# A graph network's last stage: the third-weight product made feature-major and turned back

**Profiler page.** The page is one execution under the profiler, slowest core; times in us unless marked ns, Lnnn a source line. Parts: engine busy times, 40 slices in busy tenths (PEclk is TensorE's granted clock), DMA queues, the critical chain, the costliest instruction groups (busy, mean ns, idle before and its releaser), DMA issues. The chain is left out here.

```text
span 1328.9 us, 27950 instructions
## 1 busy us (share of the span) xinstructions
PE 1234.7 (93%) x9524; PEld 1027.4 (77%) x9524; DVE 1028.7 (77%) x2412; ACT 961.9 (72%) x1873; POOL 360.1 (27%) x650
## 2 busy tenths in 40 slices
PE   6999999999999999999668899999999688899997
PEld 6799889988987998899466777777777533688886
DVE  3778777867786787778547899999999767788886
ACT  5876687577757766876445899999899677577775
POOL 0111121112111111211102433434433300455554
PEclk9999999999999999999888899999999889899999
DMA  3000100100010001000000000000000000132232
GB/s 127 1 1 17 33 0 1 33 17 0 1 48 1 1 17 33 0 1 17 20 1 1 26 25 24 32 24 24 24 24 24 32 16 0 56 95 88 86 95 72
DMA packets 19998, 37.89 MB, mean 29 GB/s; under 512 B 3280, under 2 KB 5328, under 8 KB 19792
## 3 DMA queue, kind: packets, MB, share of 16 engines
q1 hardware_dynamic: 19920, 36.86, 8.5%
HBM read 20.08 MB, written 16.78 MB: 28 GB/s over the span
## 5 line engine op out<-in xcount | busy, mean ns | idle before, releaser
L851 ACT ACTIVATE early_scratch<-banks,consts 128x256 f32<-128x256 f32 (+2 forms) x624 | 309.9, 565 | 112.9 <-PE banks L410 104.4
L408 PE MATMUL banks<-early_rounded 128*128 128x256 f32 (+2 forms) x1040 | 343.6, 330 | 32.8 <-DVE early_rounded L1048 28.9
L409 PE MATMUL banks<-early_rounded 128*128 128x256 f32 (+2 forms) x1040 | 339.9, 327 | 0.0
L410 PE MATMUL banks<-early_rounded 128*128 128x256 f32 (+2 forms) x1040 | 339.6, 327 | 0.0
L408 PEld LDWEIGHTS banks<-early_rounded 128*128 128x128 f32 x1040 | 198.2, 191 | 52.4 <-issue 17.5
L695 POOL CAST early_rounded<-early_scratch 128x512 fp32r<-128x512 f32 (+2 forms) x160 | 89.8, 574 | 492.1 <-DVE early_scratch L1043 492.1
L410 PEld LDWEIGHTS banks<-early_rounded 128*128 128x128 f32 x1040 | 198.3, 191 | 13.2
L409 PEld LDWEIGHTS banks<-early_rounded 128*128 128x128 f32 x1040 | 197.9, 190 | 12.7
L807 ACT ACTIVATE attention_scratch<-banks 128x512 f32<-128x512 f32 x256 | 139.0, 604 | 30.9 <-PE banks L1466 18.6
L858 ACT ACTIVATE early_scratch<-early_scratch 128x512 f32<-128x512 f32 (+2 forms) x176 | 86.6, 518 | 54.8 <-DVE early_scratch L1034 44.6
L1043 DVE TENSOR_TENSOR early_scratch<-early_scratch 128x512 f32<-128x512 f32 (+2 forms) x176 | 92.2, 543 | 43.8 <-ACT early_scratch L858 39.6
(11 more groups left out here) (155 smaller groups left out, 2311.2 us busy)
## 6 DMA issues: line engine op xcount, KB each, us to landing
early_scratch<-in_x_dram SPq DMA_DIRECT2D x16, 512.0 KB, 3.6
x_away<-attention_scratch SPq DMA_DIRECT2D x32, 256.0 KB, 2.0
late_scratch<-x_away SPq DMA_DIRECT2D x32, 256.0 KB, 2.7
out_dram<-late_scratch SPq DMA_DIRECT2D x32, 256.0 KB, 2.0
x_all<-in_WihT_dram SPq DMA_DIRECT2D x1, 1024.0 KB, 7.7
x_all<-in_WhhT_dram SPq DMA_DIRECT2D x1, 768.0 KB, 9.8
wqkv<-in_Wqkv_dram SPq DMA_DIRECT2D x1, 192.0 KB, 6.8
kept_scratch<-in_W_dram SPq DMA_DIRECT2D x1, 192.0 KB, 2.4
```

What stands on the lines that cost most here:

```text
L408: pe.matmul(out, wt[0], mv[0], start=start, stop=False)
L409: pe.matmul(out, wt[1], mv[0], start=False, stop=False)
L410: return pe.matmul(out, wt[0], mv[1], start=False, stop=stop)
L851: nc.scalar.activation(gate_f[lane][gate][:, 0:cols], bank(bank_set("lstm", n, unit), gate)[:, 0:cols], ACT.Tanh if gate == G else ACT.Sig ...
```

**Starting point.**

- time, median of 3 (lowest to highest): 1330.62 us (1330.23 to 1334.01)
- time of the profiled execution: 1330.62 us
- its span, first to last instruction: 1328.9 us
- mean granted TensorE clock: 0.977
- TensorE matmul busy: 1234.7 us (93%)
- VectorE busy: 1028.7 us (77%)
- ScalarE busy: 961.9 us (72%)
- GpSimd busy: 360.1 us (27%)

**Computes.**

```python
def _L3_gnn_ref(x, W, adj, bias):      # W is 3 x 128 x 128
    adj_0 = jnp.diag(jnp.diagonal(adj))
    adj_1 = jnp.triu(adj, k=1)
    adj_2 = jnp.tril(adj, k=-1)
    h = jnp.einsum('bjf,kfo->kbjo', x, W)
    out = (jnp.einsum('ij,bjo->bio', adj_0, h[0]) + jnp.einsum('ij,bjo->bio', adj_1, h[1])
           + jnp.einsum('ij,bjo->bio', adj_2, h[2]))
    return out + bias[None, None, :]
...
    x = _layernorm(x + _L0_gnn_ref(...)); x = _layernorm(x + _L1_gnn_ref(...))
    x = _layernorm(x + _L2_gnn_ref(...))
    x = _layernorm(x + _L3_gnn_ref(x, L3_gnn_W, adj, L3_gnn_bias))
```

**Patch.** The product with W3 changes its operands' roles: W3's three 128 x 128 blocks are the stationary operands and the mixes of all four batches the moving one, three products of 512 columns into bank 1, so that the result comes out with features on the partitions. It waits for all four copies of the mixes. ScalarE copies the result to SBUF and adds the bias there (a column of one value for each partition), TensorE turns it back with four transposes into bank 6, and VectorE adds x3. GpSimd's bias addition and its four buffers go. The orders of a round change on TensorE and ScalarE: on TensorE the W3 product comes first and the new transposes stand between the adjacency products and z's transposes; on ScalarE the last norm comes first, then the new copy.

```diff
--- before.py
+++ after.py
@@ -276,6 +276,7 @@
 
         c = Area(consts)
         ident = c.take(P)
+        out_bias = c.take(1)
         lstm_bias = c.take(SKIPS * 4)
         bias_parts = c.take(2 * SKIPS * 4)
         minus_half = c.take(2 * LB)
@@ -338,12 +339,11 @@
 
         kept_r = Area(sb("kept_rounded", 4 * GC + 2 * 2 * P, F32R))
         w1_r = pair(kept_r, 2 * P)
-        assert kept_r.whole.shape[1] + 15 * P <= (LANES - 1) * 4 * LC
-        kept = Area(sb("kept_scratch", 15 * P + GROUPS * 18))
+        assert kept_r.whole.shape[1] + 14 * P <= (LANES - 1) * 4 * LC
+        kept = Area(sb("kept_scratch", 14 * P + GROUPS * 18))
         raw2 = {"w1": kept.take(2 * P), "w2": kept.take(2 * P), "w3": kept.take(3 * P), "hatT": kept.take(P),
                 "adjk": kept.take(3 * P)}
         nadj, nadjT, diag = kept.take(P), kept.take(P), kept.take(P)
-        out_bias = kept.take(P)
         splits2 = [("w1", w1_r)]
         bn1_stats = kept.take(GROUPS * 2 * 6)
         bn2_stats = kept.take(GROUPS * 6)
@@ -363,11 +363,10 @@
         mid.close()
 
 
-        f3 = Area(sb("late_scratch", 24 * GC))
+        f3 = Area(sb("late_scratch", 21 * GC))
         first_all = sb("first_all", B * P)
         mix_f = [f3.take(GB * 3 * P) for _ in range(2)]
-        z_f = f3.take(GC)
-        rest_f = [f3.take(GC) for _ in range(4)]
+        z_f, oT_f = f3.take(GC), f3.take(GC)
         y3 = [f3.take(GC) for _ in range(2)]
         y4 = [f3.take(GC) for _ in range(2)]
         x3_f = [f3.take(GC) for _ in range(4)]
@@ -556,7 +555,7 @@
         z_scaled, z_turned, y3_made, y4_made = sem("z_scaled"), sem("z_turned"), sem("y3_made"), sem("y4_made")
         late_work, late_var, late_rstd, shift4 = sem("late_work"), sem("late_var"), sem("late_rstd"), sem("shift4")
         x3_kept, mixed, mixes_kept = sem("x3_kept"), sem("mixed"), sem("mixes_kept")
-        w3_sums, biased = sem("w3_sums"), sem("biased")
+        w3_sums, w3_kept, o_turned = sem("w3_sums"), sem("w3_kept"), sem("o_turned")
         x2_stored, x2_loaded = sem("x2_stored"), [sem(f"x2_loaded_{u}") for u in range(2)]
         out_ready, out_stored = sem("out_ready"), [sem(f"out_stored_{u}") for u in range(2)]
 
@@ -626,7 +625,7 @@
                 sp.wait_ge(gate_sums[lane], units_of(lane) * NGATE)
             for dst, src in ((raw2["w1"], W1T), (raw2["w2"], W2T), (raw2["w3"], W3), (nadj, adj), (nadjT, adjT)):
                 sp.dma_start(dst, src).then_inc(late_weights_in, 16)
-            sp.dma_start(out_bias, bias3.unsqueeze(0).broadcast_to([P, P])).then_inc(late_weights_in, 16)
+            sp.dma_start(out_bias, bias3.unsqueeze(1)).then_inc(late_weights_in, 16)
             for j, v in enumerate((b1, g1, be1)):
                 sp.dma_start(bn_cols[:, 2 * j:2 * j + 2], v).then_inc(late_weights_in, 16)
             for j, v in enumerate((b2, g2, be2)):
@@ -710,9 +709,8 @@
             def mix_masks():
                 pool.wait_ge(late_weights_in, 16 * LATE)
                 for k, (comp, sign) in enumerate(((ALU.is_equal, 1), (ALU.is_gt, 1), (ALU.is_gt, -1))):
-                    nc.gpsimd.affine_select(out=raw2["adjk"][:, (2 - k) * P:(3 - k) * P], in_=nadjT, compare_op=comp,
-                                            fill=0.0, base=0, pattern=[[-sign, P]], channel_multiplier=sign)\
-                      .then_inc(adjk_made, 1)
+                    nc.gpsimd.affine_select(out=raw2["adjk"][:, k * P:(k + 1) * P], in_=nadjT, compare_op=comp, fill=0.0,
+                                            base=0, pattern=[[-sign, P]], channel_multiplier=sign).then_inc(adjk_made, 1)
 
 
 
@@ -781,24 +779,13 @@
                     nc.gpsimd.tensor_tensor(shift_cols[:, (place % 2) * GB:(place % 2) * GB + GB],
                                             mean[:, GB:2 * GB], rstd[:, GB:2 * GB], ALU.mult).then_inc(shift4, 1)
 
-            def add_bias(g, place):
-                pool.wait_ge(x3_kept, g + 1)
-                wait_if(pool, y4_made, g - 3)
-                nc.gpsimd.tensor_tensor(by_batch(rest_f[place], GB), by_batch(x3_f[place], GB),
-                                        out_bias.unsqueeze(1).broadcast_to([P, GB, P]), ALU.add).then_inc(biased, 1)
-
             for head in range(8):
                 do("rstds", 0, head, head % 4)
-                if head:
-                    add_bias(head - 1, (head - 1) % 4)
             with pool.Fori(2, GROUPS // 4) as i:
                 for at in range(4):
                     do("rstds", 0, i * 4 + at, at)
-                    add_bias(i * 4 + (at - 1), (at - 1) % 4)
             for head in range(GROUPS, GROUPS + 4):
                 do("rstds", 0, head, head % 4)
-                if head == GROUPS:
-                    add_bias(GROUPS - 1, (GROUPS - 1) % 4)
 
 
         @block.scalar
@@ -953,6 +940,10 @@
                     wait_if(act, w3_sums, g - 1)
                     at = part * 3 * P
                     copy(mix_f[place % 2][:, at:at + 3 * P], banks[:, 2 + part, 0:3 * P]).then_inc(mixes_kept, 1)
+                if what == "sums":
+                    act.wait_ge(w3_sums, g + 1)
+                    wait_if(act, o_turned, g)
+                    nc.scalar.activation(oT_f, banks[:, 1, :], ACT.Identity, bias=out_bias).then_inc(w3_kept, 1)
                 if what == "norm":
                     act.wait_ge(shift4, g + 5)
                     wait_if(act, out_stored[place % 2], (g - place % 2) * 8)
@@ -964,8 +955,8 @@
                                                    bias=shift_cols[:, at:at + 1], scale=rstd[:, GB + b:GB + b + 1])
                     ins.then_inc(out_ready, 1)
 
-            late_groups(act, [("scaled", 0, 0), ("mixed", 0, 3), ("mixed", 1, 3), ("mixed", 2, 3), ("mixed", 3, 3),
-                              ("norm", 0, 6)], do)
+            late_groups(act, [("norm", 0, 6), ("sums", 0, 4), ("scaled", 0, 0), ("mixed", 0, 3), ("mixed", 1, 3), ("mixed", 2, 3),
+                              ("mixed", 3, 3)], do)
 
 
         @block.vector
@@ -1250,11 +1241,9 @@
 
             def add_fourth(g, place):
                 st = late_cols(place % 2)[0]
-                dve.wait_ge(w3_sums, g + 1)
-                dve.wait_ge(biased, g + 1)
+                dve.wait_ge(o_turned, g + 1)
                 wait_if(dve, out_ready, g - 1)
-                nc.vector.tensor_tensor(y4[place % 2], banks[:, (1, 6)[place % 2], :], rest_f[place], ALU.add)\
-                  .then_inc(y4_made, 1)
+                nc.vector.tensor_tensor(y4[place % 2], banks[:, 6, :], x3_f[place], ALU.add).then_inc(y4_made, 1)
                 dve.wait_ge(y4_made, g + 1)
                 for b in range(GB):
                     ins = nc.vector.bn_stats(st[:, GB + b, :], y4[place % 2][:, b * P:(b + 1) * P])
@@ -1263,7 +1252,7 @@
             def norm_third(g, place):
                 _, _, _, mean, _, rstd = late_cols(place % 2)
                 dve.wait_ge(late_rstd, g + 1)
-                wait_if(dve, biased, g - 3)
+                wait_if(dve, y4_made, g - 3)
                 wait_if(dve, mixed, (g - 3) * GB)
                 for b in range(GB):
                     ins = nc.vector.tensor_scalar(x3_f[place][:, b * P:(b + 1) * P],
@@ -1525,17 +1514,22 @@
                     pe.matmul(banks[:, 2 + part, 0:3 * P], x3_f[place][:, part * P:(part + 1) * P], raw2["adjk"],
                               start=True, stop=True).then_inc(mixed, 1)
                 if what == "sums":
-                    wait_if(pe, y4_made, g - 1)
+                    pe.wait_ge(mixes_kept, g * GB + GB)
+                    wait_if(pe, w3_kept, g)
+                    mixes = mix_f[place % 2].rearrange("q (b k t) -> q b k t", b=GB, k=3)
+                    for k in range(3):
+                        ins = pe.matmul(by_batch(banks[:, 1, :], GB), raw2["w3"][:, k * P:(k + 1) * P],
+                                        mixes[:, :, k, :], start=k == 0, stop=k == 2)
+                    ins.then_inc(w3_sums, 1)
+                if what == "back":
+                    pe.wait_ge(w3_kept, g + 1)
+                    wait_if(pe, y4_made, g)
                     for b in range(GB):
-                        pe.wait_ge(mixes_kept, g * GB + b + 1)
-                        mix = mix_f[place % 2][:, b * 3 * P:(b + 1) * 3 * P]
-                        for k in range(3):
-                            ins = pe.matmul(banks[:, (1, 6)[place % 2], b * P:(b + 1) * P],
-                                            mix[:, (2 - k) * P:(3 - k) * P],
-                                            raw2["w3"][:, k * P:(k + 1) * P], start=k == 0, stop=k == 2)
-                    ins.then_inc(w3_sums, 1)
-
-            late_groups(pe, [("mix", 0, 3), ("mix", 1, 3), ("mix", 2, 3), ("mix", 3, 3), ("sums", 0, 4), ("turn", 0, 0)], do)
+                        ins = pe.transpose(banks[:, 6, b * P:(b + 1) * P], oT_f[:, b * P:(b + 1) * P], ident)
+                    ins.then_inc(o_turned, 1)
+
```

(2 more changed lines are left out.)

**Forecast.** TensorE paces the last stage, but a new loop through ScalarE was to set its rounds: 0.35 to 0.5 us more, 32 times, plus about 1 us at the end; 1330.6 + 13, predicted 1343.5 us, range 1338 to 1351.

**After the run.** Slower: a run takes 0.98% more time than it did.

The kernel after takes 1344.39 us, the median of four runs (1343.46 to 1345.23), against 1332.13 us for the kernel before in the same comparison: a ratio of 1.0098, 95% interval 1.0082 to 1.0115. It is slower by about 1%, some 12 us. All ten executions of the kernel after on record lie between 1343.46 and 1349.43 us.

The account below looks back on a forecast made before the run.

Parts of the forecast that it names:

- The pace is TensorE's, so only TensorE's work counts: Last stage's rounds of 5.70 us: TensorE, busy 20.00 of 20.00 us, sets the pace; removing GpSimd's bias addition returns nothing.
- The wide W3 product saves about 0.10 us: TensorE's round: three 512-column W3 products take 2.58 us like the adjacency products, instead of 2.68, saving about 0.10 us.
- Four transposes cost 0.44 us: TensorE's round: the added transposes of the W3 result cost the same as those of z, +0.44 us.
- The loop through ScalarE's new pass and scaling: W3 product, ScalarE's new pass, scaling, four copies, next W3 product: 6.15 us plus latency, less overlap; round 6.05 to 6.2 us.
- The last groups add about 1 us: End of the last stage: the last groups' chain, with a copy and a turn more, adds about 1 us.
- The sum of 13 us: Whole kernel: 0.35 to 0.5 us more in 32 rounds, 11 to 16 us, and about 1 us at the end.
- The way to not slower: W3 product: 24 weight loads are costly, three wide products take 2.2 us or less, about 1330 us; same 0.03, faster 0.03.

**Why the prediction was right, and which steps missed.**

The main cause is a round of 6.03 us on TensorE instead of 5.70, and two things hold it there together. The first is TensorE's work: the four transposes that turn the result back cost 0.44 us a round, and the three wide products save only 0.11 us on the twelve short ones. Four such transposes added to the kernel before, with nothing else changed, lengthened its round from 5.70 to 6.14 us, the stage by 14.2 us and its median time from 1330.61 to 1346.91 us. The second is the new order, which wants all four of ScalarE's copies of the mixes before the W3 product that stands first in a round, while the last copy waits for the adjacency products of the round before: with the transposes taken out it still took 6.00 us a round and 1343.77 us, and with the W3 product (and ScalarE's order) put back behind the adjacency products as well it took 5.59 us a round and 1332.08 us. The two causes don't add up: taking away the first alone returned 0.6 us between the medians (1343.77 against 1344.39, with overlapping intervals) and 1.5 us of the stage in the traces, since the second stands 0.03 us a round under it.

- **The pace is TensorE's, so only TensorE's work counts: right.** The prediction read this from TensorE's 20.00 busy us of 20.00. The stretches of the kernel after show the same at full clock, and GpSimd, whose bias addition went, only waits longer: 145 us for VectorE at its costliest line, against 76 before.
- **The wide W3 product saves about 0.10 us: right.** 2.68 us for twelve products of 128 columns became 2.57 us for three of 512. The columns streamed are the same 1536, and with them all but 4% of the time. 2.57 us for 1536 columns at the granted clock of 1.00 (2.4 GHz) is four clock cycles a column. By this the trace agrees with the Trainium skill, page "FP8 and Floating Point Precision", section "TensorE Precision Notes", which says that true FP32 takes four passes through the array.
- **Four transposes cost 0.44 us: right.** They were priced from the transposes of z and measured at 0.44 us in the kernel after. The Trainium skill, page "TensorE: Matmul & The Clock Gate", section "Part 4: PE-mode transpose", gives about 275 ns for a 128 x 128 transpose inside one kernel (its figure for one in isolation is for bf16) and says that its output goes to PSUM. The trace's mean record of 273 ns, in float32, agrees, but four in a row start 0.11 us apart, and it is this spacing that the round pays.
- **The loop through ScalarE's new pass and scaling sets the round at 6.05 to 6.2 us: the step that missed.** The prediction added up the full durations of the W3 product, the new pass, the scaling and four copies to 6.15 us. On the chip ScalarE's instructions start before the last one's record ends: 0.58 us from the new copy to the scaling, 0.70 from there to the first copy, and 0.37 from copy to copy. With 2.57 + 0.21 ahead, three spacings, the last copy's 0.49 and 0.05 behind, that loop comes to an estimated 5.71 us, well under TensorE's work. The fourth copy starts 0.55 us behind the third instead, 0.20 us behind the end of the adjacency products' issue: it waits for TensorE. So the loop that stands next leaves the new pass and the scaling out: W3 product 2.57, adjacency products 2.58, 0.20 to ScalarE, last copy 0.49, 0.05 back, together 5.89 us. In the kernel after it has 0.14 us of slack, and TensorE's 6.03 us set the round. Where it binds, the W3 product also loads its first weights in the open, 0.11 us more, so that its round is 6.00 us and only 0.03 us below. With the four transposes left out the rounds took those 6.00 us, also the last ones, in which ScalarE has nothing to scale. The prediction did say that there is a loop, but put it over the wrong instructions, and did not say that it would matter more with the transposes gone than with them.
- **The last groups add about 1 us, for a copy and a turn more in their chain: too small.** Beside the 28 rounds (+9.5 us) the stage's two ends add 3.8 us. TensorE's last four groups pay the transposes as well (4 x 0.44 = 1.8 us, less 0.4 for the wide products): 1.3 us. In the three rounds without z TensorE waits about 0.3 us for the last copy and loads its first weights in the open, 0.11 us, together 1.2 us. Before the very last transposes it waits 0.95 us for the new ScalarE copy (1339.05 - 1335.42 - 2.68). And the first W3 product comes only 2.2 us earlier in the stage than before, where its new place, one set of adjacency products sooner, would give 2.6: 0.35 us. Those terms give the 3.8 us.
- **The sum of 13 us came out partly by luck**, because these two misses went opposite ways: per round 0.33 us (6.03 against 5.70), just under the 0.35 to 0.5 that was forecast, and 3.8 us at the ends instead of 1. The 0.33 us is what the prediction had worked out for TensorE's own work (0.34) before it took the loop for slower.
- **The way to not slower, that the short products pay heavily for their 24 weight loads and three wide ones take 2.2 us or less: ruled out.** The three took 2.57 us. The wide product with its six loads, without the transposes and in the old place, brought the round down by 0.11 us to 5.59, and the kernel's time was 1332.08 us against 1330.61, with an interval of the ratio of 0.9996 to 1.0017.

Left open: the wide product in the old place, without the transposes, shortened the stage by 1.3 us in its trace, but not the measured time. The stages ahead of it, whose steps are the same, ended anywhere from 1130.88 to 1136.36 us in the five profiled executions. The granted clock there differs (0.93 between 1000 and 1100 us in the kernel before, 0.90 in the other four), but no run shows why, so a gain of 0.1% can't be told. A kernel with both the transposes and the old order wasn't tried; from the rounds measured it would come to an estimated 6.03 us as well (6.14 with the short products, less 0.11).

**What to carry to other kernels.**

Where TensorE is busy without a gap and both operands come in blocks of 128, as here, swapping the stationary and the moving operand leaves the streamed columns as they are (1536 a group). What it saved was only what weight switching really cost, 0.11 us a group, read as the difference of two start-to-start times, and the transposes that it called for were paid in full. Before removing a cost from the pacing engine, write down the next loop behind it, over the other engines and with the start-to-start times of their instructions, and look at what the last instruction of that loop really waits for. Here it lay 0.03 us a round under the first, so that removing 0.44 us of work returned almost nothing until the order was changed too.

**What the runs showed of the hardware.**

- A wait of TensorE costs more than its gap. When the W3 product had waited for ScalarE, its weight load started with it rather than 0.11 us ahead, and the product took 2.68 instead of 2.57 us.
- Twenty-four weight loads of 128 x 128 float32 showed 2.97 us of busy time in a round, but six instead of them shortened the product by only 0.11 us. Nearly all of the loads' time lay under the products.
- ScalarE's start-to-start times are well under the durations of its records: 0.58 us for a 512-column pass of 0.69 us, 0.70 us for one of 0.80 us, and 0.37 us for a 384-column copy of 0.49 us.
